# Order and size of the first loads of a decoder layer: value and gate weights first, x turned's first tile in two pieces

### What is the reference?

```
qkv = x @ w_qkv;  q, k, v = elu(q) + 1, elu(k) + 1, v       # 16 heads of 64
gate = sigmoid(x @ w_gate)
out = numerator(q, cumsum(k v)) / (q . cumsum(k) + 1e-6) * gate
x = layernorm(x + out @ w_out)
score = (x W_q + b_q) (ctx W_k + b_k) / 4                    # 16 heads of 16
x = layernorm(x + softmax(score) (ctx W_v + b_v) W_o + b_o)
x = layernorm(x + real(ifft(fft(x) @ w_freq)) + bias)
```

### Which lines change?

The first half of the value and gate weights becomes piece 0. The first tile of x turned becomes two pieces of 256 tokens, each with its own load, copy and subtraction; they are pieces 1 and 2. The second half of the weights is piece 3, the second tile of x turned piece 4; all others move up by one number. On the host, x turned's first tile is laid out as two contiguous halves. TensorE's first product waits for the piece that holds its tokens. Its order changes too: for the first tile, the products with the low part of the weights now come ahead of those with the low part of x; for the second tile, all four products of high parts come first, and then the low parts' products block by block.

```diff
--- before.py
+++ after.py
@@ -14,7 +14,7 @@
 RSQRT_SEED = 0x5F3759DF
 TERMS = [(0, 0), (1, 0), (2, 0), (0, 1), (1, 1), (0, 2)]
 ALL_TERMS = 16 * len(TERMS)
-def decoder_kernel(nc, x, x_turned, ctx_turned, w_kv, w_vg_first, w_vg, w_qk, w_out, w_qo, qk_bias, b_v, b_o, w_spec_in, f_bias,
+def decoder_kernel(nc, x, x_turned_first, x_turned, ctx_turned, w_kv, w_vg_first, w_vg, w_qk, w_out, w_qo, qk_bias, b_v, b_o, w_spec_in, f_bias,
                    consts, dft, out):
     T, C = x.shape[1] * P, x.shape[2]
     H = 16
@@ -166,7 +166,7 @@
         mix_hi_done = sem("mix_hi_done")
         mix_lo_done = sem("mix_lo_done")
         filled = sem("filled")
-        XT0, VG00, XT1, VG01, QK0, CTX0, KEY, CTX1, VALUE, VG1, QK1, VG2, VG3, OUT0, QK2, QK3, OUT1, QO = range(18)
+        VG00, XT00, XT01, VG01, XT1, QK0, CTX0, KEY, CTX1, VALUE, VG1, QK1, VG2, VG3, OUT0, QK2, QK3, OUT1, QO = range(19)
         VG0 = (VG00, VG01)
         QK = (QK0, QK1, QK2, QK3)
         def k_tiles(r, k=NC):
@@ -182,8 +182,9 @@
             KEY: (wx_hi[:, WK], wx_lo[:, WK], k_tiles(raw[:, 0:512]), w_kv[0]),
             CTX1: (tb_hi[:, 1], tb_lo[:, 1], raw_ctx[:, 512:1024], ctx_turned[1]),
             VALUE: (wx_hi[:, WV], wx_lo[:, WV], k_tiles(raw[:, 512:1024]), w_kv[1]),
-            XT0: (ta_hi[:, 0], ta_lo[:, 0], raw[:, 4096:4608], x_turned[0]),
-            XT1: (ta_hi[:, 1], ta_lo[:, 1], raw[:, 4608:5120], x_turned[1]),
+            XT00: (ta_hi[:, 0, 0:HALF], ta_lo[:, 0, 0:HALF], raw[:, 4096:4352], x_turned_first[0]),
+            XT01: (ta_hi[:, 0, HALF:T], ta_lo[:, 0, HALF:T], raw[:, 4352:4608], x_turned_first[1]),
+            XT1: (ta_hi[:, 1], ta_lo[:, 1], raw[:, 4608:5120], x_turned),
             VG00: (wvg_hi[:, 0, 0], wvg_lo[:, 0, 0], raw[:, 1024:1536], w_vg_first[0]),
             VG01: (wvg_hi[:, 1, 0], wvg_lo[:, 1, 0], raw[:, 1536:2048], w_vg_first[1]),
             QK0: (four_heads(wqk_hi[:], 0), four_heads(wqk_lo[:], 0), queries_keys(raw[:, 2048:3072]), w_qk[0]),
@@ -381,18 +382,20 @@
             def values_product(c, t, bank, i, j):
                 return pe.matmul(ps[bank][:], ta[i][:, c, t * P:(t + 1) * P], (wvg_hi, wvg_lo)[j][:, c, 0, :],
                                  start=c == i == j == 0, stop=c == j == 1, skip_group_check=True)
-            pe.wait_ge(w_hi_done, VG00 + 1)
             for t, bank in enumerate(FIRST_VALUES):
+                pe.wait_ge(w_hi_done, (XT00, XT01)[t // 2] + 1)
                 values_product(0, t, bank, 0, 0)
-            pe.wait_ge(w_lo_done, XT0 + 1)
-            for t, bank in enumerate(FIRST_VALUES):
-                values_product(0, t, bank, 1, 0)
             pe.wait_ge(w_lo_done, VG00 + 1)
             for t, bank in enumerate(FIRST_VALUES):
                 values_product(0, t, bank, 0, 1)
-            pe.wait_ge(w_lo_done, VG01 + 1)
+            for t, bank in enumerate(FIRST_VALUES):
+                pe.wait_ge(w_lo_done, (XT00, XT01)[t // 2] + 1)
+                values_product(0, t, bank, 1, 0)
+            pe.wait_ge(w_hi_done, XT1 + 1)
             for t, bank in enumerate(FIRST_VALUES):
                 values_product(1, t, bank, 0, 0)
+            pe.wait_ge(w_lo_done, XT1 + 1)
+            for t, bank in enumerate(FIRST_VALUES):
                 values_product(1, t, bank, 1, 0)
                 values_product(1, t, bank, 0, 1).then_inc(full_act[bank], 1)
             pe.wait_ge(w_lo_done, QK0 + 1)
@@ -683,7 +686,7 @@
             def wait_split(n):
                 sp.wait_ge(w_hi_done, n + 1)
                 sp.wait_ge(w_lo_done, n + 1)
-            for n in range(XT0, VG2):
+            for n in range(VG00, VG2):
                 load(n)
             sp.dma_start(ident_mask[:], consts).then_inc(ident_landed, 16)
             wait_split(VG1)
@@ -855,7 +858,7 @@
                 full(T0)
                 act.activation(ktok.rearrange("p c j -> p (c j)"), ps[T0][:, 0:3 * P], ACT.Copy
                                ).then_inc(evacuated[T0], 1)
-            for n in range(XT0, QK0):
+            for n in range(VG00, QK0):
                 split(n)
             act.dma_start(qk_col[:], qk_bias).then_inc(cols_landed, 16)
             def first_of_keys(m):
@@ -1107,7 +1110,7 @@
                 after(ins)
                 dve.sem_inc(ready, 1)
                 dve.sem_inc(evacuated[bank], 1)
-            for n in range(XT0, VG1):
+            for n in range(VG00, VG1):
                 split(n)
             dve.wait_ge(filled, 4)
             elu(q1[:, 0, :], 0)
@@ -1256,7 +1259,8 @@
     shared = {name: np.ascontiguousarray(a) for name, a in shared.items()}
     def rows(a):
         return np.ascontiguousarray(a.reshape(-1, P, a.shape[-1]))
-    maps = [{"x": np.ascontiguousarray(by_partition(xs[c])), "x_turned": rows(xs[c].T),
+    maps = [{"x": np.ascontiguousarray(by_partition(xs[c])), "x_turned_first": np.ascontiguousarray(xs[c].T[0:P].reshape(P, 2, -1).swapaxes(0, 1)),
+             "x_turned": np.ascontiguousarray(xs[c].T[P:2 * P]),
              "ctx_turned": rows(contexts[c].T), **shared} for c in range(n_cores)]
     nc = bacc.Bacc("TRN2", target_bir_lowering=False)
     args = [nc.dram_tensor("in_" + name, a.shape, mybir.dt.from_np(a.dtype), kind="ExternalInput").ap()
```

### What did one profiled run look like?

The page is one execution under the profiler, slowest core; times in us unless marked ns, Lnnn a source line. Parts: engine busy times, 40 slices in busy tenths (PEclk is TensorE's granted clock), DMA queues, the critical chain, the costliest instruction groups (busy, mean ns, idle before and its releaser), DMA issues.

```text
span 197.0 us, 3761 instructions; the slowest of 8 cores (196.1 to 197.0 us)
## 1 busy us (share of the span) xinstructions
PE 182.2 (92%) x1413; PEld 137.1 (70%) x1413; DVE 140.7 (71%) x343; ACT 108.3 (55%) x221; POOL 40.2 (20%) x59
## 2 busy tenths in 40 slices
PE   0899999999999999999989989999999999999970
PEld 0788888888988889888879864535555555656640
DVE  0457667698885958668787765998988889361483
ACT  4399746657236461452511638456777877585442
POOL 8200960000000870000530003385033000000000
PEclk9999999999999999999999999999999999999997
DMA  6991794000200599307100023120130000000002
GB/s 131 288 313 67 271 283 115 5 2 0 89 21 0 90 124 130 86 3 232 34 5 0 0 55 67 42 67 14 47 84 17 2 0 4 1 0 3 0 0 106
DMA packets 9234, 13.78 MB, mean 70 GB/s; under 512 B 1280, under 2 KB 6080, under 8 KB 9088
## 3 DMA queue, kind: packets, MB, share of 16 engines
q1 hardware_dynamic: 8624, 13.14, 27.0%
q0 software_dynamic: 160, 0.26, 0.6%
q10 hardware_dynamic: 432, 0.13, 0.3%
HBM read 9.83 MB, written 0.52 MB: 53 GB/s over the span
## 4 chain that ended last, share of the span: by engine, by line
PE 77%; DVE 11%; ACT 4%; DMA 3%; issue 2%; SPq 1%; ACTq 0%; POOL 0%; DVEq 0%; POOLq 0%
PE ps_PJ L246 20%; PE ps_OA L556 8%; PE ps_T L246 6%; PE ps_T L545 5%; PE ps_S L330 4%; PE ps_S L526 4%; PE ps_OA L375 3%; PE ps_OB L375 3%; DVE rowmax L1175 3%; PE ps_PJ L545 2%; PE ps_S L246 2%; PE ps_T L382 2%; PE ps_OB L372 2%; PE ps_S L382 2%; DMA arena<-in_w_vg_first 2%; PE ps_OA L341 2%
## 5 line engine op out<-in xcount | busy, mean ns | idle before, releaser
L1175 DVE TENSOR_REDUCE rowmax<-ps_S 128x1 f32<-128x512 f32 x43 | 27.9, 682 | 2.6 <-PE ps_S L526 2.6
L971 ACT ACTIVATE arena<-ps_T 128x512 f32<-128x512 f32 x33 | 18.4, 594 | 4.7 <-PE ps_T L545 4.7
L1029 DVE SCALAR_TENSOR_TENSOR arena<-arena 128x512 f32<-128x512 f32 x16 | 12.2, 764 | 7.3 <-ACT arena L847 7.3
L846 ACT ACTIVATE arena<-ps_PJ 128x512 f32<-128x512 f32 x16 | 9.7, 606 | 12.6 <-PE ps_PJ L246 12.6
L545 PE MATMUL ps_T<-arena,keys_area 98*128 98x256 bf16 x86 | 15.9, 273 | 0.4 <-ACT arena L971 0.3
L526 PE MATMUL ps_S<-keys_area,arena 96*128 96x512 bf16 x43 | 16.0, 382 | 0.1
L1175 DVE TENSOR_REDUCE rowmax<-ps_PJ 128x1 f32<-128x512 f32 x21 | 14.3, 682 | 1.1 <-PE ps_PJ L526 1.1
L770 POOL MEMSET keys_area<- 2x8192 bf16 x1 | 6.9, 6919 | 36.8 <-DVE wqk_lo L1024 36.8
L246 PE MATMUL ps_PJ<-ta_hi,wqk_hi 128*128 128x512 f32 x32 | 13.3, 415 | 0.0
L556 PE MATMUL ps_OA<-arena,v 128*32 128x256 f32 x176 | 12.9, 386 | 0.0
L246 PE MATMUL ps_PJ<-ta_lo,wqk_hi 128*128 128x512 f32 x32 | 12.6, 392 | 0.0
(11 more groups left out here) (313 smaller groups left out, 494.7 us busy)
## 6 DMA issues: line engine op xcount, KB each, us to landing
keys_area<-arena SPq DMA_DIRECT2D x12, 128.0 KB, 5.9
arena<-arena SPq DMA_DIRECT2D x22, 64.0 KB, 2.6
keys_area<-in_w_vg SPq DMA_DIRECT2D x2, 512.0 KB, 6.8
keys_area<-in_w_qk SPq DMA_DIRECT2D x2, 512.0 KB, 6.6
arena<-in_w_out SPq DMA_DIRECT2D x2, 512.0 KB, 5.0
arena<-in_w_spec SPq DMA_DIRECT2D x1, 1024.0 KB, 5.1
arena<-in_x_turned SPq DMA_DIRECT2D x2, 256.0 KB, 4.7
arena<-in_w_vg_first SPq DMA_DIRECT2D x2, 256.0 KB, 5.0
```

The costliest lines, as they stand in the source:

```text
L846: act.activation(e_part[:, side, :], ps[PJ[side]][:], ACT.Exp)
L971: act.activation(probs[n % 3][:, 2 * jj:2 * jj + 2, :], ps[bank][:].rearrange("p (h t) -> p h t", h=2), ACT.Exp).then_inc(evacuated[bank], 1)
L1029: dve.scalar_tensor_tensor(dst, e_part[:, side, :], 1.0, r_part[:, side, :], ALU.min, ALU.add).then_inc(evacuated[PJ[side]], 1)
L1175: dve.tensor_reduce(dst, ps[bank][:], X, ALU.max).then_inc(evacuated[bank], 1)
```

### How fast was the old version?

| | us |
|---|---|
| median of 3 runs | 199.39 (199.32 to 199.43) |
| time of the profiled execution | 198.86 |
| its span on the slowest core (core 1) | 197.0 |
| spans of the eight cores | 196.1 to 197.0 |
| TensorE busy | 182.2 (92%) |
| VectorE busy | 140.7 (71%) |
| ScalarE busy | 108.3 (55%) |

### What happened to the run time?

About level: a run takes 0.36% more time than it did.

| | before | changed |
|---|---|---|
| median of 6 runs each, us | 199.51 (199.32 to 199.74) | 200.23 (199.94 to 200.57) |
| ratio to before, 95% interval | | 1.0036, 1.0022 to 1.005 |
| profiled execution, us | 198.86 | 199.97 |
| spans of the eight cores, us | 196.1 to 197.0 | 196.0 to 198.2 |

The predicted time was 199.06 us, in a range of 198.6 to 199.6. The measured 200.23 us lies above the range, and the change makes the kernel slower where it was expected to be about 0.3 us faster. Here and in the experiments, executions in which half of the chip ran at a lower clock, or which took over 1.5% more than the fastest of their kernel, are left out of medians and ratios.

The account below looks back on a forecast made before the run. TensorE was taken to bound the kernel where the change acts; an earlier first product, 0.24 to 0.42 us, about 0.33, with no new wait, gave 199.39 - 0.33 = 199.06 us, range 198.6 to 199.6.

Parts of the forecast that it names:

- The first product starts 0.24 to 0.42 us earlier: TensorE's first product, from 5.43 to about 5.01 us: 0.24 us from the shorter copy, 0.18 from a dropped DMA wait.
- the 0.39 us that was taken from ScalarE's read of PSUM: Time assumed for ScalarE's 128x256 copy, the only piece between the copied weights and the first product.
- What moves that first product should shift the whole chain behind it by the same amount, unless a new wait appears: TensorE's opening: after one 5.4 us wait it never waits in 75 us, so about 0.33 us carries through.
- no new wait: x turned's second tile, as fifth load, is ready near 9.25 us, up to 0.45 later; first twelve products end near 9.9.
- The expected 8.60 us: Landing forecast by bytes for x turned's second tile as fifth load, where the fourth landed before.
- the 0.45 us allowed for: Possible further delay of the second tile's high part, beyond 9.25 us, if the added load's issue counts.
- The way to the slower side: Second tile lands only at 9.91 us, copy ends 10.54, TensorE waits some 0.65 us; about 199.8 us; slower had 0.13.

### Why was the prediction wrong?

**The main cause.** The tile of 256 KB that TensorE needs first (half of the turned x) was divided into two loads of 128 KB, and this division costs the time. Three kernels with that division took 1.0036 (1.0022 to 1.005), 1.0049 (1.0019 to 1.0079) and 1.0052 (1.002 to 1.0084) of the time before; three kernels with the same new order and the tile in one load took 0.9996 (0.9977 to 1.0015), 1.0003 (0.9979 to 1.0028) and 0.9985 (0.9962 to 1.0009). Single intervals of the two groups touch (1.0028 against 1.0019), the groups as a whole do not mix. What the traces show beside it is later landings and more waits. With the load divided, the second half landed at 5.55 us on the mean of the cores, while the whole tile in one load landed at 4.65 us; the weights of queries and keys landed at 10.33 instead of 10.12 us, and at 9.58 us in the kernel before; the key weights landed at 13.96 us, against 13.59 with one load and 11.84 in the kernel before. These are single executions, and the key weights vary by more than a microsecond between them. Over all nine traces the query and key weights landed at 10.33 to 10.57 us in the four with one tile in two loads, and at 9.58 to 10.25 us in the five without; the second half landed at 5.55 to 5.93 us where the tile was divided, the whole tile behind the weights at 4.49 to 4.89 us. Without extra products, TensorE's gaps up to the first query product (what lies above 0.43 us between the starts of two products) were 0.38 to 0.64 us in the three with a divided load, and 0.17 to 0.24 us in the three without. Which of the waits carries the time is not shown: the kernel in which other products were put into the gap ahead of the second half was no faster (1.0049), and the key weights were late with the undivided load too.

**"The first product starts 0.24 to 0.42 us earlier" was right.** It starts 0.35 us earlier on the mean of the eight cores (4.89 instead of 5.24 us). The copy of 128x256 took 0.40 to 0.42 us against the 0.39 us that was taken from ScalarE's read of PSUM.

**"What moves that first product should shift the whole chain behind it by the same amount, unless a new wait appears": this is the step that failed, together with "no new wait".** The prediction took the absence of waits on one core of the kernel before for a chain bound by TensorE alone, with room behind it. On two of the other seven cores TensorE had waited 0.3 us for the second half of the value and gate weights even then. The opening is a balance of two things that end at about the same time: TensorE's products, about ten of the first 24 at a slow rate, and the landing of the pieces. This is seen where TensorE was kept busy with nine extra products from 1.5 us on. In the changed kernel this cut the cost of the slow rate (the time over 0.233 us from one product to the next, up to 0.43 us) from 2.19 to 0.97 us, but the gaps grew from 0.64 to 1.60 us, and the stage behind the opening began no earlier (22.32 against 22.06 us). With the tile in one load the slow rate fell from 2.08 to 0.59 us, and that stage began only 0.28 us earlier. Time given to TensorE in this opening is mostly turned into waits for loads. That an earlier start is used up in the same way is argued from this.

**The start may also be worth less at the slow rate.** Products of 512 columns follow each other every 0.427 us at first, which is the level of 1.2 GHz, and every 0.233 us later, near the level of 2.4 GHz. No tie of the rise to the start is seen: over the 48 core records of six kernels without extra products, the first product began between 4.5 and 6.0 us, the rise came between 7.9 and 11.5 us, and the correlation of the two is below 0.1. The scatter is wide: the rise moves by 0.10 us for 1 us of start, with a standard error of 0.44, so 48 records hardly exclude a full tie. If the rise stays where it is, 0.35 us of earlier start is 0.35 / 0.427 = 0.82 product done, which saves 0.82 x 0.233 = 0.19 us, by this estimate. The rise came at about 10.1 us in the change against 9.4 us before, and on single cores the slow rate cost 1.5 to 2.4 us before and 1.5 to 2.8 us in the change, so the 0.32 us between their means can be chance. The Trainium skill, page "TensorE: Matmul & The Clock Gate", Part 1, says that the count of slow products changes from run to run of one kernel (it names 6, 11 and 14). This case's trace of the kernel before agrees: it was 7 to 13 on the eight cores of one execution.

**"No new wait" was wrong.** The prediction followed one later piece, x turned's second tile, and there its outcome was right: TensorE did not wait for it. The landing time agreed by luck. The expected 8.60 us was one core's, and the piece landed at 8.68 us on the mean; but by means the fourth load of the kernel before, whose place it was to take, landed at 8.01 us, so it came 0.67 us later than that, more than the 0.45 us allowed for. The prediction looked at neither neighbour. The second half of the first tile was passed over: it landed at 5.55 us, and on four of eight cores TensorE stood still for 0.2 to 0.5 us after two products. And the further load moves everything behind it: the key weights are issued at 4.01 instead of 3.54 us, one issue later, and TensorE waited for them on three cores for 0.4, 0.4 and 1.3 us. Two of those are the slowest cores of the trace (198.0 and 198.2 us), the third took 197.6 us. On two more cores it waited for the low part of the query and key weights, 0.2 and 0.5 us.

**The sum.** On the mean of the cores of one execution each: -0.35 us at the start, +0.32 us at the slow rate, +0.40 us in gaps before the first query product, +0.34 us between it and the first key product (most of it the wait for the key weights). That is +0.71 us, and the spans of these two executions are 0.75 us apart. That the medians are 0.72 us apart too is partly luck, as the traced execution of the kernel before was a quick one: it took 198.86 us, its timed runs 199.32 to 199.74 us.

**The way to the slower side was named, but with the wrong piece.** The prediction had the second tile landing at 9.91 us and a time of 199.8 us. (Its own numbers, a wait of 0.65 us less the gain of 0.33 us, give 199.7 us.) The shape was right, a load that lands too late; the pieces were the half before it and the query, key and later weights behind it.

**A reason that fell.** After the result, the gap after the first two products was held to keep TensorE slow for longer. With other products put into that gap, it closed, the slow rate cost 2.47 us instead of 2.19, and the kernel took 1.0049 of the time before.

**What stays open.** Whether the second load costs by its further issue (0.47 us of SyncE's queue) or by its rows of 1 KB in place of 2 KB, which raised the packets of the first 20 us on core 0 from 1920 to 2064, was not separated. The kernel before with its second tile in two loads took 1.0013 (0.9995 to 1.0031), and its cores' spans were 0.19 us longer on the mean, with a standard error of 0.09: about half of what two kernels with the divided first tile lost there (0.38 and 0.45 us). That the rest comes from the tile being the one that TensorE waits for is argued, not shown. Nor are the landings and the slow rate cleanly parted: with nine products ahead, 0.38 us of slow rate still lay between the kernels with a divided load and with one. And the key weights can be late without the division: with the first tile in one load TensorE waited for them on four cores, 0.8 to 1.1 us each, in sum more than in the changed kernel, and yet that kernel's time was 0.9996 of the one before.

### What carries over to other kernels?

A chain without waits is not a chain that one engine binds. Before counting an earlier start as gained, list for the next 10 us when each piece lands and when it is used, and ask which of them has less slack than the gain; here cutting TensorE's slow rate in the opening by 0.8 to 1.5 us, with nine products of ones ahead of its work, shortened the cores' spans by 0.2 us at best. Dividing an early load so that its first half is ready sooner can charge its second half and the loads queued behind it: here 0.35 us was won at the start, and the time was 0.72 us longer. Dividing the copy and leaving the load whole cost nothing that could be measured (0.9996 of the time before), although it gained nothing either.

### What was not expected of the hardware?

Two loads of 128 KB are not served like one of 256 KB at the start of this kernel. Behind the first weights, the whole tile landed at 4.65 us; divided, its halves landed at 4.28 and 5.55 us. The DMA rate has a dip between about 4 and 6 us in the traces, and the second half falls into it. The share of the DMA engines and the rate on core 0 in 40 slices of 0 to 20 us, first of the kernel before, then of the changed one:

```profile
DMA  0005699939906997989999989941399999960000
GB/s 0 0 0 37 74 373 410 320 70 311 45 0 164 324 381 270 332 291 356 385 295 164 176 53 86 74 33 49 123 381 398 411 403 410 400 244 29 0 0 0
```

```profile
DMA  0000599619689989999999946992289999997410
GB/s 0 0 0 0 131 363 361 164 57 98 117 139 246 270 274 307 307 291 348 266 254 242 127 25 49 115 66 41 53 291 340 406 443 398 409 356 292 166 53 6
```

A second dip is in both; in the changed kernel it goes to 25 to 127 GB/s between 11 and 14.5 us. It came on four of eight cores in each of the two traces. In the kernel before the key weights on core 0 were through ahead of it (landed at 10.95 us); in the changed one, issued half a microsecond later, they were behind it (15.78 us), almost five microseconds later. The waits for the key weights go with this dip: in the changed kernel they fell on cores 0, 3 and 7, three of the four that had it (0, 3, 6 and 7), and in the kernel with the tile in one load on cores 0, 5, 6 and 7, four of the five that had it (on the fifth, core 3, the key weights were through at 11.41 us). So which cores wait changes between executions, with the division and without it. What makes the dips was not looked into.

The Trainium skill, page "DMA: Bandwidth & Descriptors", section "Queues, rings and completion order", says that SyncE's loads share one ring on each of sixteen DMA engines, taken in ring order, and that a later load may still finish before an earlier one. The landings agree: the first twelve loads of the nine traces landed in the order of issue but for two cases, both in the kernel before with its second tile in two loads. On its core 2 the third load landed at 5.06 us and the second at 5.31 us, on core 6 at 4.85 and 5.27 us.

Keeping TensorE busy ahead of its work can backfire. In the kernel before with nine products of ones ahead of its work, TensorE on core 2 waited 1.98 us up to 10.55 us; in the windows from 11 to 15 us its granted clock was 0.57 and 0.58, spacings were 0.43 us again, and the core's span was 199.1 us where others had 196.5 us. The granted clock reads 1.00 in the first 10 us of this trace and of those of the kernel before and of the changed one, though products were 0.43 us apart at first in the last two: for the first slow stretch of a kernel the spacing of products tells more than that column.
